# A block of channel mixing and routed experts on one core: six experts added by one-hot products, and both accumulators of three chunks added by TensorE

## The chip, the cores and the metric

One Trainium2 chip, one of its cores. The metric is the device time in microseconds (us) of the kernel, the median of several executions.

## The reference

The input x is 16 images of 128 channels by 16 x 16 pixels, float32. With a layer norm over channels `_ln_c` and one over a token `_ln_t` the reference computes

```
W = product of 32 Householder reflections of V       (128 x 128)
x = x + W @ _ln_c(x)                                 per pixel
t = tokens of x                                      (4096 tokens x 128)
h = _ln_t(t) @ W_router + b_router ; Sm = softmax(h) (4096 x 32)
for each expert e of 32: its 128 tokens with the largest Sm[:, e]
    act  = silu(tokens @ W_up[e // 4] + b_up[e // 4])      (128 x 341)
    Eout = act @ W_down[e] + b_down[e]                     (128 x 128)
    y[those tokens] += Sm[those tokens, e] * Eout
x = t + y, written back as images
```

A token can be chosen by any number of experts, from none to 32. The part that matters here is the last line of the loop, the sum of 32 x 128 weighted rows into 4096 token rows, and the final addition and transposition.

## The kernel before

Everything runs on one core, in five streams (SyncE, GpSimd, ScalarE, VectorE, TensorE) that are ordered by semaphores. Tokens are held in 8 chunks of 512 (`CH`), each of 4 tiles (`TPC`) of 128.

The first 60 us compute the mixing, the normalised tokens, the router's softmax and the threshold of each expert. SyncE stores the mixed tokens as the start of accumulator 0 in device memory (L418) and zeros as the start of accumulator 1 (L414). TensorE, ScalarE and VectorE then find the row numbers of each expert's 128 tokens (`find`, `token_number`, `idx`), and GpSimd gathers them, one indirect transfer for each expert (`gather`, L497).

The experts' two layers run on TensorE in nine units (`up` L1131 to L1136, `down` L1138 to L1151), with ScalarE's SiLU between them (L628). VectorE scales each expert's output into `eo` (L958), which shares its memory with the input buffer `X`.

The sum over experts is made in two ways. The outputs of the first 27 experts (`SCATTERED`) are added by GpSimd to rows in device memory by an indirect transfer with an addition, `scatter` (L501 to L508). They go by turns into two accumulators (`INTO`, L71), so that a scatter waits only for the earlier ones into the same accumulator (`s_sc`). The last one always goes into accumulator 0. The other five experts (`ON_PE`) are added by TensorE: VectorE builds for each a one-hot matrix of 128 slots by 4096 tokens in bf16, in four pieces of 1024 columns (`token_onehot`, L923 to L929), and TensorE multiplies it with the expert's output, which `split` (L931 to L938) cuts into three bf16 parts (`parts`). So each expert takes 3 parts x 8 chunks = 24 matmuls of 512 columns (L1167 to L1173). They accumulate in the eight PSUM banks, one bank for each chunk (`out_bank`, L379).

Three one-hot buffers (`HOTS`) lie in memory of down-projection weights that are used up (`hot`, L257). The one-hots of the first three of these experts are built between the scalings of experts 10 to 13, 17 to 20 and 25 to 28 (`HOT_AFTER`); those of the others are built at the end (L961 to L963), each when the products from the buffer's former content are done (`s_hotu`). `split` is called twice: ahead of the scaling of expert 29 for the first two experts, and after the last one for the other three. TensorE starts its products when all 32 outputs are scaled (L1166).

When all scatters are done, both accumulators are loaded, chunk by chunk, 256 KB each: accumulator 1 into `y1` by ScalarE's queue (L630 to L632), which waits for its own scatters only, and accumulator 0 into `y0` by SyncE's queue (L431 to L433). Here `y0`, `y1`, `ysum`, `yo` are the buffers `x1`, `xf`, `x1`, `X` (L253): the sum has the same memory as `y0`. Both loads of chunk g raise the same semaphore `s_y[g]`. VectorE adds y0 and y1 of each chunk (L965 to L967). TensorE adds the sum to the chunk's bank and transposes it at once, by four float32 matmuls with an identity (L1174 to L1178). In the profile a float32 matmul is two records, so a chunk is eight. ScalarE copies the bank to `yo` (L635), and SyncE stores it (L434 to L436); the stores stand behind the loads of `y0` on SyncE's queue.

Of the kernel before, what the change touches and what calls it, by code (L numbers as in the profile page):

```python
# [16 lines left out]
P = 128  # L17
CH = TOK // 512
TPC = 4
# [42 lines left out]

ON_PE = 5
SCATTERED = E - ON_PE
HOTS = 3
HOT_PARTS = 4
HOT_AFTER = (10, 17, 25)

# [46 lines left out]
def metaformer_block(nc, x, V, w_router, b_router, w_up, b_up, w_down, b_down, c32, c16, ch16, ccol, out):  # L117
# [7 lines left out]
    with ctx:  # L125
        def sb(name, shape, dt=f32):
            return ctx.enter_context(nc.sbuf_tensor(name, shape, dt))
# [4 lines left out]
        def sem(name):  # L132
            return ctx.enter_context(nc.semaphore(name))
# [5 lines left out]
        def c_(name, n=P):  # L139
            return k32[0:n, slice(*C32[name])]  # L140

        ident, centre = c_("ident"), c_("centre")
# [101 lines left out]
        zero = sb("zero", [P, 1024])  # L244
        slot_token = sb("slot_token", [P, ON_PE])

# [6 lines left out]
        y0, y1, ysum, yo = x1, xf, x1, X  # L253
# [3 lines left out]
        def hot(k):  # L257
            w = wdn[:, (k % HOTS) * 8:(k % HOTS + 1) * 8, :, :]
            return w.rearrange("p e j c -> p (e j c)").bitcast(bf16)


        rest = key[:, :, :].rearrange("p g n -> p (g n)")[:, 0:ON_PE * C].rearrange("p (k c) -> p k c", k=ON_PE)
        S16 = S[:, :, :].rearrange("p t e -> p (t e)").bitcast(bf16)
        parts = [S16[:, 0:ON_PE * C], S16[:, CH * P:CH * P + ON_PE * C], zero[:, :].bitcast(bf16)[:, 0:ON_PE * C]]
        parts = [t.rearrange("p (k c) -> p k c", k=ON_PE) for t in parts]

# [93 lines left out]
        s_hot = sem("token_onehot_ready")  # L360
        s_hotu = sem("token_onehot_used")
        s_sc = [sem(f"scattered{i}") for i in range(2)]
        s_y = [sem(f"y_loaded{g}") for g in range(CH)]
        s_ys = sem("y_summed")
        s_yT = sem("y_transposed")
        s_yo = sem("y_out_ready")
# [10 lines left out]
        acc_v = [a.rearrange("(p g u) c -> g p u c", g=CH, u=TPC) for a in acc]  # L377

        def out_bank(g):  # L379
            return (PZ[:, 0, :], PZ[:, 1, :], PT[:, 0, :], PT[:, 1, :], PM[:, 0, :], PM[:, 1, :], PZ[:, 2, :], PZ[:, 3, :])[g]  # L380
# [10 lines left out]
        def per_chunk(t, g):  # L391
            return t[:, g * TPC:(g + 1) * TPC, :]

        @block.sync
        def _(sp):
# [34 lines left out]
            sp.dma_start(columns, ccol.to_broadcast([P, TOK])).then_inc(s_col, 16)  # L430
            sp.wait_ge(s_sc[0], 16 * INTO.count(0))  # L431
            for g in range(CH):
                sp.dma_start(per_chunk(y0, g), acc_v[0][g]).then_inc(s_y[g], 16)  # L433
            for g in range(CH):  # L434
                sp.wait_ge(s_yo, g + 1)
                sp.dma_start(out_v[g // 2, g % 2], yo[:, g, :].rearrange("p (u n) -> p u n", u=TPC)).then_inc(s_out, 16)  # L436
# [85 lines left out]
        def _(a):  # L522
# [106 lines left out]
            a.wait_ge(s_rows_x, 16 * CH)  # L629
            a.wait_ge(s_sc[1], 16 * INTO.count(1))  # L630
            for g in range(CH):
                a.dma_start(per_chunk(y1, g), acc_v[1][g]).then_inc(s_y[g], 16)  # L632
            for g in range(CH):
                a.wait_ge(s_yT, g + 1)
                nc.scalar.activation(yo[:, g, :], out_bank(g), ACT.Copy).then_inc(s_yo, 1)  # L635
# [2 lines left out]
        def _(v):  # L638
# [212 lines left out]
            with v.If_ne(failed, 0):  # L851
# [13 lines left out]
                for j in range(FULL_EXP_ROUNDS):  # L865
                    f = 2.0 ** (2 ** (FULL_EXP_ROUNDS - 1 - j))
# [56 lines left out]
            def token_onehot(k, q):  # L923
                if k >= HOTS and q == 0:
                    v.wait_ge(s_hotu, k - HOTS + 1)
                n = TOK // HOT_PARTS
                r = slice(q * n, (q + 1) * n)
                nc.vector.tensor_scalar(hot(k)[:, r], columns[:, r], slot_token[:, k:k + 1], None, ALU.is_equal, ALU.add,  # L928
                                        accum_out=found_in[:, k * HOT_PARTS + q:k * HOT_PARTS + q + 1]).then_inc(s_hot, 1)  # L929

# [15 lines left out]
            for e in range(E):  # L946
                if e == HOT_AFTER[0]:
                    v.wait_ge(s_col, 16)
                for k, at in enumerate(HOT_AFTER):
                    if at <= e < at + HOT_PARTS:  # L950
                        token_onehot(k, e - at)
                if e == SCATTERED + ON_PE // 2:
                    v.wait_ge(s_rows_s, 16 * CH)
# [6 lines left out]
            split(ON_PE // 2, ON_PE)  # L960
            for k in range(HOTS, ON_PE):  # L961
                for q in range(HOT_PARTS):
                    token_onehot(k, q)  # L963

            for g in range(CH):  # L965
                v.wait_ge(s_y[g], 32)
                nc.vector.tensor_tensor(per_chunk(ysum, g), per_chunk(y0, g), per_chunk(y1, g), ALU.add).then_inc(s_ys, 1)  # L967

        @block.tensor
        def _(pe):  # L970
            mm = nc.tensor.matmul
# [53 lines left out]
            for g in range(CH + KEYS_LAG):  # L1025
                if g < CH:
# [3 lines left out]
                    for u in range(TPC):  # L1030
                        ins = mm(PZ[:, 2 * (g % 2) + u // 2, (u % 2) * W_:(u % 2 + 1) * W_], X[:, g, u * P:(u + 1) * P], stage_w[:, :],  # L1031
                                 start=True, stop=True)
# [61 lines left out]
            for g in range(GROUPS):  # L1094
                if g == 0:
                    pe.wait_ge(s_selT, 1)
                if g == GROUPS // 2:
                    pe.wait_ge(s_selp2, 1)
                ins = mm(PZ[:, g // 4, (g % 4) * P:(g % 4 + 1) * P], selT[:, g // 4, (g % 4) * P:(g % 4 + 1) * P], tri16,
                         start=True, stop=True)  # L1100
# [66 lines left out]
            for k in range(ON_PE):  # L1167
                pe.wait_ge(s_part, 1 if k < ON_PE // 2 else 2)
                pe.wait_ge(s_hot, HOT_PARTS * (k + 1))
                for j in range(3):  # L1170
                    for g in range(CH):
                        ins = mm(out_bank(g), parts[j][:, k, :], hot(k)[:, g * 512:(g + 1) * 512], start=(k == 0 and j == 0), stop=False)  # L1172
                ins.then_inc(s_hotu, 1)  # L1173
            for g in range(CH):  # L1174
                pe.wait_ge(s_ys, g + 1)
                for u in range(TPC):
                    ins = mm(out_bank(g)[:, u * P:(u + 1) * P], ysum[:, g * TPC + u, :], ident, start=False, stop=(u == TPC - 1))  # L1177
                ins.then_inc(s_yT, 1)  # L1178
# [19 lines left out]
```

## Time and profile before

| what | value |
|---|---|
| median of 3 runs | 188.58 us (188.14 to 191.13) |
| profiled execution, its own time | 190.06 us |
| span of the profiled execution | 188.0 us |
| mean granted TensorE clock | 0.815 |
| PE busy | 132.1 us (70%) |
| DVE busy | 99.9 us (53%) |
| ACT busy | 80.4 us (43%) |
| POOL busy | 107.0 us (57%) |
| all DMA | 28.37 MB, mean 151 GB/s |

The span runs from the first to the last instruction; the execution's own time is 2.06 us more. PE is TensorE, PEld its loading of weights, DVE is VectorE, ACT is ScalarE, POOL is GpSimd, SP is SyncE. Busy shares are means over the whole span. Times in rows are us from the start of the span unless they are marked ns; L506 is line 506 of the kernel. The trace names a buffer by its first name, without numbers: the loads of accumulator 0 are `x<-acc`, those of accumulator 1 `xf<-acc`, the adds `x<-x,xf`, the copies and stores `X<-PZ` and `out<-X`, and a one-hot is `wdn`.

### The profile page before, as it was taken

To read this page: it belongs to the slowest core of one execution; us is meant where nothing else is said; L and a number is where in the kernel's file an instruction comes from. 1 tells how busy PE (TensorE), PEld (TensorE's weight loads), DVE (VectorE), ACT (ScalarE), POOL (GpSimd) and SP (SyncE) were. 2 spreads that over 40 slices of the span, in tenths; PEclk is the share of its full clock that TensorE was granted. 3 is DMA by queue.
4 is the path that set the end of the run, shared out by engine and by line. 5 is a ranking of instruction groups with operands and counts; after the bars stand their busy time and mean duration, and the time that the engine had idled before them with its cause. 6 is when DMAs were issued, how large, how long until landed. Compare 5 with 4: busy or idle time off the path is not lost.

```text
span 188.0 us, 2417 instructions
## 1 busy us (share of the span) xinstructions
PE 132.1 (70%) x673; PEld 87.0 (46%) x673; DVE 99.9 (53%) x409; ACT 80.4 (43%) x290; POOL 107.0 (57%) x119
## 2 busy tenths in 40 slices
PE   0999973652321634568999999997699999600892
PEld 0556863540100512246666677766434444200892
DVE  1464998985578389801111955829917940000910
ACT  3167799554798277855555333540000000000252
POOL 2018668998632037877777777876687778700000
PEclk9999999576555555559999999999579999965588
DMA  4999999999966334322222224333343334389967
GB/s 89 302 327 322 290 292 244 224 400 320 246 186 189 91 126 167 73 67 55 70 70 70 56 49 36 36 31 28 28 42 28 31 28 42 28 231 344 363 183 234
DMA packets 33662, 28.37 MB, mean 151 GB/s; under 512 B 6832, under 2 KB 27376, under 8 KB 33520
## 3 DMA queue, kind: packets, MB, share of 16 engines
q1 hardware_dynamic: 26785, 21.70, 39.8%
q0 software_dynamic: 5424, 4.39, 16.2%
q10 hardware_dynamic: 1440, 2.13, 3.4%
q8 instruction: 5, 0.08, 0.2%
q14 instruction: 8, 0.07, 0.1%
HBM read 17.53 MB, written 10.68 MB: 150 GB/s over the span
## 4 chain that ended last, share of the span: by engine, by line
PE 37%; POOL 23%; DVE 13%; issue 12%; DMA 9%; ACT 4%; SPq 0%; POOLq 0%
POOL acc L506 10%; PE PT L1136 7%; PE PZ L1150 6%; PE PM L1136 6%; DMA acc<-X,idx 4%; POOL rs L467 4%; DMA x<-acc 3%; PE PZ L1177 3%; PE PM L1150 3%; POOL rs L460 3%; PE PT L983 3%; POOL act L473 2%; DVE junk L916 2%; POOL act L470 2%; DMA k<-in_const_f 2%
## 5 line engine op out<-in xcount | busy, mean ns | idle before, releaser
L506 POOL DMA_INDIRECT acc<-X,idx x27 | 42.0, 1556 | 13.9 <-issue 8.7
L497 POOL DMA_INDIRECT xg<-token_rows,idx x32 | 30.6, 955 | 20.4 <-DVE idx L913 11.9
L928 DVE TENSOR_SCALAR_CACHE_REDUCE wdn<-wide,slot_token 128x1024 bf16<-128x1024 f16 x20 | 25.0, 1273 | 5.7 <-PE PZ L1172 5.7
L635 ACT ACTIVATE X<-PZ 128x512 f32<-128x512 f32 x4 | 2.4, 597 | 52.1 <-PE PZ L1177 52.1
L1031 PE MATMUL PZ<-stage_w,X 128*128 128x192 f32 x64 | 16.0, 407 | 6.4 <-DVE act L757 5.9
L958 DVE TENSOR_SCALAR X<-PZ,xg 128x128 f32<-128x128 f32 x22 | 7.6, 349 | 21.3 <-PE PZ L1150 21.1
L1150 PE MATMUL PZ<-wdn,act 128*128 128x128 f32 x132 | 18.2, 284 | 1.0 <-DVE X L958 1.0
L1150 PEld LDWEIGHTS PZ<-wdn,act 128*128 128x128 f32 x132 | 16.6, 197 | 2.1 <-DVE X L958 1.4
L1031 PEld LDWEIGHTS PZ<-stage_w,X 128*128 128x128 f32 x64 | 13.2, 236 | 8.3 <-DVE act L757 7.5
L967 DVE TENSOR_TENSOR x<-x,xf 128x512 f32<-128x512 f32 x8 | 5.2, 693 | 21.5 <-DMA x<-acc 21.5
L1136 PE MATMUL PT<-xgT,wup 128*128 128x512 f32 (+3 forms) x28 | 14.5, 602 | 2.0 <-ACT xgT L619 2.0
L628 ACT ACTIVATE act<-PT,bup 128x512 f32<-128x512 f32 (+3 forms) x14 | 9.0, 640 | 13.7 <-PE PT L1136 13.7
L1177 PE MATMUL PZ<-k,x 128*128 128x128 f32 x32 | 5.7, 353 | 11.4 <-DVE x L967 11.4
L1136 PE MATMUL PM<-xgT,wup 128*128 128x512 f32 (+3 forms) x26 | 12.9, 578 | 0.7 <-ACT xgT L619 0.6
L1172 PE MATMUL PZ<-wdn,S 128*128 128x512 bf16 x40 | 12.3, 413 | 1.0 <-DVE X L958 1.0
L628 ACT ACTIVATE act<-PM,bup 128x512 f32<-128x512 f32 (+3 forms) x13 | 8.3, 636 | 10.2 <-PE PM L1136 10.2
L557 ACT ACTIVATE act<-act,mn 128x32 f32<-128x32 f32 x32 | 9.8, 308 | 5.8 <-DVE mn L761 5.8
L1113 PE MATMUL PZ<-cum,onehot 32*128 32x129 f16 x32 | 6.0, 266 | 7.7 <-DVE idx L913 4.4
L720 DVE SCALAR_TENSOR_TENSOR x<-PZ,rs,xg 128x128 f32<-128x128 f32 x32 | 9.0, 343 | 3.8 <-PE PZ L1031 2.4
L1177 PEld LDWEIGHTS PZ<-k,x 128*128 128x128 f32 x32 | 5.4, 262 | 11.9 <-DVE x L967 11.9
L467 POOL TENSOR_TENSOR rs<-ve,mhalf 128x4 f32<-128x4 f32 x8 | 8.1, 1007 | 3.4 <-DVE ve L742 3.3
L589 ACT ACTIVATE xf<-x,shift,rs 128x128 f32<-128x128 f32 x24 | 9.4, 478 | 0.0
(178 smaller groups left out, 276.8 us busy)
## 6 DMA issues: line engine op xcount, KB each, us to landing
X<-in_x SPq DMA_DIRECT2D x8, 256.0 KB, 5.2
acc<-zero SPq DMA_DIRECT2D x4, 512.0 KB, 6.1
acc<-x SPq DMA_DIRECT2D x8, 256.0 KB, 5.2
token_rows<-xf SPq DMA_DIRECT2D x8, 256.0 KB, 2.3
xf<-acc ACTq DMA_DIRECT2D x8, 256.0 KB, 5.1
x<-acc SPq DMA_DIRECT2D x8, 256.0 KB, 6.7
out<-X SPq DMA_DIRECT2D x8, 256.0 KB, 2.4
wup<-in_L_ffn_W_up SPq DMA_DIRECT2D x1, 1364.0 KB, 7.8
```

The source lines that it names most:

```text
L467: link(nc.gpsimd.tensor_tensor(rs2[:, g, :], ve2[:, g, :], mhalf[:, :], ALU.pow))
L497: nc.gpsimd.indirect_dma_start(out=xg[:, e, :], out_offset=None, in_=rows[:, :], in_offset=bass.IndirectOffsetOnAxis(ap=idx[:, e:e + 1], a ...
L506: nc.gpsimd.indirect_dma_start(out=acc[i][:, :], out_offset=bass.IndirectOffsetOnAxis(ap=idx[:, e:e + 1], axis=0), in_=eo[:, e, :], in_off ...
L557: ins = nc.scalar.activation(pr[:, g, u, :], lg[:, g, u, :], ACT.Exp, bias=mn[:, g, u:u + 1], scale=-1.0, accum_out=sm[:, g, u:u + 1])
L589: ins = nc.scalar.activation(xf[:, t, :], x1[:, t, :], ACT.Identity, bias=shift2[:, g, u:u + 1], scale=rs2[:, g, u:u + 1])
L628: nc.scalar.activation(act[0:fn, k % 2, j, 0:n * P], src, ACT.Silu, bias=bup[0:fn, j, e0 // PER:e0 // PER + 1]).then_inc(s_act, 1)
L928: nc.vector.tensor_scalar(hot(k)[:, r], columns[:, r], slot_token[:, k:k + 1], None, ALU.is_equal, ALU.add, accum_out=found_in[:, k * HOT_ ...
L1031: ins = mm(PZ[:, 2 * (g % 2) + u // 2, (u % 2) * W_:(u % 2 + 1) * W_], X[:, g, u * P:(u + 1) * P], stage_w[:, :], start=True, stop=True)
L1136: mm(dst, wup[:, e0 // PER, f0:f0 + fn], xgT[:, k % 2, 0:n * P], start=True, stop=True).then_inc(s_up, 1)
L1150: ins = mm(down_bank(e), act[0:rows_, k % 2, j, q * P:(q + 1) * P], w, start=(j == 0), stop=(j == 2))
L1172: ins = mm(out_bank(g), parts[j][:, k, :], hot(k)[:, g * 512:(g + 1) * 512], start=(k == 0 and j == 0), stop=False)
L1177: ins = mm(out_bank(g)[:, u * P:(u + 1) * P], ysum[:, g * TPC + u, :], ident, start=False, stop=(u == TPC - 1))
```

## The change

`ON_PE` goes from 5 to 6, so 26 experts are scattered, 13 into each accumulator, and one expert more is added by one-hot products. Its one-hot is the sixth, built at the end like the fourth and fifth. The first `split` now takes three experts and so does the second.

The two loads of a chunk get semaphores of their own. For chunks 0 to 2 (`DIRECT`) VectorE adds nothing. TensorE adds accumulator 1 by four identity matmuls each for these three chunks, right after the one-hot products, and later accumulator 0 in the place where it read the sum. `ysum` and `y0` are the same memory, so the matmul's text is unchanged. For the other five chunks VectorE sums as before.

```diff
@@ -62,9 +62,10 @@
 
 
 
-ON_PE = 5
+ON_PE = 6
 SCATTERED = E - ON_PE
 HOTS = 3
+DIRECT = 3
 HOT_PARTS = 4
 HOT_AFTER = (10, 17, 25)
 
@@ -360,7 +361,8 @@
         s_hot = sem("token_onehot_ready")
         s_hotu = sem("token_onehot_used")
         s_sc = [sem(f"scattered{i}") for i in range(2)]
-        s_y = [sem(f"y_loaded{g}") for g in range(CH)]
+        s_y0 = [sem(f"y0_loaded{g}") for g in range(CH)]
+        s_y1 = [sem(f"y1_loaded{g}") for g in range(CH)]
         s_ys = sem("y_summed")
         s_yT = sem("y_transposed")
         s_yo = sem("y_out_ready")
@@ -430,7 +432,7 @@
             sp.dma_start(columns, ccol.to_broadcast([P, TOK])).then_inc(s_col, 16)
             sp.wait_ge(s_sc[0], 16 * INTO.count(0))
             for g in range(CH):
-                sp.dma_start(per_chunk(y0, g), acc_v[0][g]).then_inc(s_y[g], 16)
+                sp.dma_start(per_chunk(y0, g), acc_v[0][g]).then_inc(s_y0[g], 16)
             for g in range(CH):
                 sp.wait_ge(s_yo, g + 1)
                 sp.dma_start(out_v[g // 2, g % 2], yo[:, g, :].rearrange("p (u n) -> p u n", u=TPC)).then_inc(s_out, 16)
@@ -629,7 +631,7 @@
             a.wait_ge(s_rows_x, 16 * CH)
             a.wait_ge(s_sc[1], 16 * INTO.count(1))
             for g in range(CH):
-                a.dma_start(per_chunk(y1, g), acc_v[1][g]).then_inc(s_y[g], 16)
+                a.dma_start(per_chunk(y1, g), acc_v[1][g]).then_inc(s_y1[g], 16)
             for g in range(CH):
                 a.wait_ge(s_yT, g + 1)
                 nc.scalar.activation(yo[:, g, :], out_bank(g), ACT.Copy).then_inc(s_yo, 1)
@@ -962,8 +964,9 @@
                 for q in range(HOT_PARTS):
                     token_onehot(k, q)
 
-            for g in range(CH):
-                v.wait_ge(s_y[g], 32)
+            for g in range(DIRECT, CH):
+                v.wait_ge(s_y0[g], 16)
+                v.wait_ge(s_y1[g], 16)
                 nc.vector.tensor_tensor(per_chunk(ysum, g), per_chunk(y0, g), per_chunk(y1, g), ALU.add).then_inc(s_ys, 1)
 
         @block.tensor
@@ -1171,8 +1174,15 @@
                     for g in range(CH):
                         ins = mm(out_bank(g), parts[j][:, k, :], hot(k)[:, g * 512:(g + 1) * 512], start=(k == 0 and j == 0), stop=False)
                 ins.then_inc(s_hotu, 1)
+            for g in range(DIRECT):
+                pe.wait_ge(s_y1[g], 16)
+                for u in range(TPC):
+                    mm(out_bank(g)[:, u * P:(u + 1) * P], y1[:, g * TPC + u, :], ident, start=False, stop=False)
             for g in range(CH):
-                pe.wait_ge(s_ys, g + 1)
+                if g < DIRECT:
+                    pe.wait_ge(s_y0[g], 16)
+                else:
+                    pe.wait_ge(s_ys, g - DIRECT + 1)
                 for u in range(TPC):
                     ins = mm(out_bank(g)[:, u * P:(u + 1) * P], ysum[:, g * TPC + u, :], ident, start=False, stop=(u == TPC - 1))
                 ins.then_inc(s_yT, 1)
```

## Rows read from the trace of the kernel before

**Rows 1.** The chain of waits from 155 us on: start us, us, what.
```profile
160.31 0.69 issue
...
163.00 4.59 DMA acc<-X,idx
...
167.60 6.05 DMA x<-acc
...
173.67 0.70 DVE x L967
...
180.89 1.79 PE PM L1177 x16
...
184.50 0.60 ACT X L635
```

**Rows 2.** L506, the 27 scatters.
```profile
DMA to landing us min/median/max: 3.2/3.3/4.6
```

**Rows 3.** GpSimd's timeline: start us, us, what [idle before <- until].
```profile
128.25 1.55 POOL L506 DMA_INDIRECT acc<-X,idx  x1 [1.50 <-DVE X L958]
...
142.16 1.55 POOL L506 DMA_INDIRECT acc<-X,idx  x1 [0.30 <-issue]
...
153.03 1.55 POOL L506 DMA_INDIRECT acc<-X,idx  x1 [1.10 <-DMA acc<-X,idx]
...
163.00 1.55 POOL L506 DMA_INDIRECT acc<-X,idx  x1 [0.45 <-issue]
```

**Rows 4.** Windows: us, busy us (records) of PE PEld DVE ACT POOL, PEclk, DMA share, GB/s.
```profile
139.00:163.00 24.00, 24.00 (x111) 10.64 (x109) 9.77 (x16) 0.00 (x0) 17.80 (x13) 1.00 0.35 31
163.00:166.30 3.30, 0.01 (x1) 0.00 (x0) 0.00 (x0) 0.00 (x0) 1.55 (x1) 1.00 0.63 72
...
174.40:180.00 5.60, 5.58 (x26) 5.58 (x27) 4.55 (x7) 1.25 (x3) 0.00 (x0) 0.50 0.83 303
...
179.00:182.00 3.00, 3.00 (x25) 3.00 (x24) 0.09 (x1) 1.37 (x3) 0.00 (x0) 0.84 0.43 137
182.00:186.00 4.00, 2.46 (x23) 2.27 (x21) 0.00 (x0) 2.21 (x4) 0.00 (x0) 1.00 0.96 276
165.00:177.00 12.00, 2.58 (x12) 2.58 (x13) 3.15 (x5) 0.47 (x1) 0.00 (x0) 0.55 1.00 328
```

**Rows 5.** Timeline of all engines from 132 us: splits, first products, a build.
```profile
132.44 0.29 DVE L935 CAST S<-X 128x256 bf16<-128x256 f32 x1
...
133.56 0.43 DVE L938 TENSOR_TENSOR zero<-key,S 128x256 bf16<-128x256 f32 x1
...
134.80 0.58 DVE L935 CAST S<-X 128x384 bf16<-128x384 f32 x1
...
135.78 1.06 PE L1172 MATMUL PT<-wdn,S 128*128 128x512 bf16 x2
...
136.40 0.56 DVE L938 TENSOR_TENSOR zero<-key,S 128x384 bf16<-128x384 f32 x1
136.63 1.06 PE L1172 MATMUL PM<-wdn,S 128*128 128x512 bf16 x2
...
142.33 1.28 DVE L928 TENSOR_SCALAR_CACHE_REDUCE wdn<-wide,slot_token 128x1024 bf16<-128x1024 f16 x1 [5.37 <-PE PZ L1172]
```

**Rows 6.** Timeline of all engines from 174 us: identity products, adds.
```profile
174.42 3.78 PE L1177 MATMUL PZ<-k,x 128*128 128x128 f32 x16 [11.41 <-DVE x L967]
174.54 4.55 DVE L967 TENSOR_TENSOR x<-x,xf 128x512 f32<-128x512 f32 x7 [0.17 <-DMA x<-acc]
```

**Rows 7.** L632, the first three loads of the second accumulator.
```profile
DMA to landing us min/median/max: 3.5/3.7/3.9
```

**Rows 8.** L433, the last load of the first accumulator.
```profile
L433 SPq DMA_DIRECT2D x<-acc x1: 535/535/535, 171.7 to 171.7; - x1
...
DMA to landing us min/median/max: 6.7/6.7/6.7
```

**Rows 9.** L436, the eight stores.
```profile
DMA to landing us min/median/max: 2.3/2.4/2.5
```

## The prediction

> **What bounds the kernel now.** I read the chain of waits over the last 33 us first [rows 1]. It shows three owners in turn: GpSimd's scatters, the loads of the two accumulators, and then TensorE's identity products with one copy and one store behind them. Everything the change touches lies in this stretch, so a part is worth what it takes off this chain and nothing more.
>
> The scatters run as two interleaved chains, one per accumulator. A scatter waits until the last one into the same accumulator has landed: 3.3 us in the median [rows 2] and 0.69 us of issue behind it [rows 1] make 4.0 us for two. On GpSimd's timeline [rows 3] the starts go from 153.03 to 163.00 in five intervals, 1.99 us each, against 1.55 us for the instruction alone. So the landing sets this pace, and one scatter fewer takes about 2.0 us off.
>
> From 139 us to 163 us TensorE streams products of one-hots without a gap at granted clock 1.00: 24.00 us for 111 records, 0.216 us each [rows 4]. Its first ones, near 136 us, took 0.85 us for two, 0.43 us each [rows 5]: the lower of its two levels, 1.2 GHz. From 163.0 to 174.4 it has nothing to do. The granted clock is still 1.00 until 166.3 and is 0.50 in the first 5.6 us of the identity products [rows 4]. Two chunks of these, sixteen records, take 3.78 us at the low clock [rows 6] and 1.79 us at the high one [rows 1]: 1.89 and 0.89 us a chunk.
>
> The 16 loads of the sum move at DMA share 1.00 between 165 and 177 us; then the share falls to 0.43 from 179 to 182 us, where the stores wait for TensorE, and is 0.96 in the last stretch, where stores alone run [rows 4]. That last number decides my forecast: the stores now leave at TensorE's pace of 0.89 us a chunk, and at that pace they already fill the transfers.
>
> **The change part by part.**
>
> *One scatter fewer (26).* Takes 2.0 us off the last landing of the first accumulator (five intervals in 9.97 us [rows 3]). The last scatter still overlaps the first loads of the other accumulator and lands in 4.59 us [rows 1]; nothing there changes.
>
> *One more expert's one-hots on VectorE: 4 more builds.* One is 1.28 us [rows 5], 5.1 us in all. For slot 5 they come after the products of k=2, at about 153 us, and VectorE has nothing else to do until its first add at 173.67 [rows 1]; TensorE asks for them at about 163.6 us. Nothing waits for them directly. But do they slow the scatters? During the builds of k=3 and k=4 five intervals took 10.87 us (142.16 to 153.03) and behind them 9.97 us (153.03 to 163.00) [rows 3]: 0.9 us for eight builds. Bounds for four: 0, as some scatters under builds keep the short pace, and 1.2 us, which is the longest idle time in front of a scatter (1.50 us before the one at 128.25) less the usual 0.30 [rows 3]. I take 0.4 us, half of 0.9.
>
> The Trainium skill (SBUF — State Buffer, Who interferes with whom) says that GpSimd is shut out of the shared port by VectorE's two-port modes, and that the `tensor_scalar` form which also writes its accumulator has none of these. These builds are that form; by that rule the term is 0 and the forecast 0.4 us lower. The rows above show a longer spacing under the builds; what causes it they don't show.
>
> *Split of the experts' outputs.* The first split now takes three experts, as the second does: 134.80 to 136.96 is 2.16 us, against 132.44 to 133.99, 1.55 us [rows 5]. It stands on VectorE ahead of the last three outputs, for which TensorE's first product waits, so the products begin 0.6 us later, near 135.6 us.
>
> *24 more products.* 3 parts by 8 chunks, at 0.216 us: 5.2 us. Products end at 163.0 + 0.6 + 5.2 = 168.8 us. Now this lies under the waiting of 11.4 us. Bounds: before, products were slow for the 4.0 us from 135 to 139 us, which cost 2.0 us; if it is twice as long, they end at 170.8 us, and if they are never slow, at 166.8 us. I take 168.8 us.
>
> *Second accumulator's chunks 0 to 2 on TensorE.* 12 identity products, three chunks at 0.89 us: 2.7 us, 168.8 to 171.5 us. Their loads are issued from 164.30 and land within 3.5 to 3.9 us [rows 7]; moved up by 1.6 us, they are there at 167.4 at the latest. No wait is added. The separate semaphores of the two loads cost VectorE one wait more for each of five chunks, no instruction that shows.
>
> *First accumulator's chunks.* The load lands 6.05 us after its issue at 167.60 [rows 1]. With the last scatter 2.0 - 0.4 = 1.6 us earlier, chunk 0 lands at 172.05. It needs no add: the 0.75 us from 173.67 to the first product at 174.42 [rows 1, 6] are gone. TensorE has been busy until 171.5, so its clock is still high: eight chunks by 0.89 us are 7.1 us and end at 179.2 against 184.48, 5.3 us earlier. VectorE's add for chunk 3 is ready at 172.05 + 3 x 0.68 + 0.75 = 174.8 us and TensorE comes to it at 174.7: no wait that counts (seven adds take 4.55 us [rows 6], 0.65 us each, under 0.89).
>
> *Stores.* Here part of those 5.3 us is lost. Stores stand behind the loads of the first accumulator on SyncE's queue. The last load was issued at 171.7 and took 6.7 us [rows 8], landing at 178.4, so now at 176.8; from 173.65 that is 0.68 us a chunk. The first store is issued at 172.05 + 0.95 + 0.60 = 173.6, so three or four are queued when the loads end, and from there transfers set the pace: 8 x 0.89 = 7.1 us gives 183.9, if a backlog moves at the share of 0.96; with the share of 1.00 seen for the loads it is 0.86 us each, 183.7. Before, the last store was issued behind the last copy (184.50 + 0.60 [rows 1]) and took 2.4 us [rows 9], landing at 187.5, 0.45 us before the end of the span. New span: 183.8 + 0.45, so 184.2 us, 3.8 us less.
>
> **Sum.** -2.0 (scatter) + 0.4 (builds) - 2.2 (from the landing of the last load to the end of the span it was 188.0 - 178.4 = 9.6 us and is 184.2 - 176.8 = 7.4, as the hole in the transfers is gone) = -3.8 us. Against the profiled execution's own 190.06 us that is 186.3; it lay 1.5 us above the median of the runs shown, 188.58, so against this 184.8 us, 2.0% less. This is just where a measurement begins to tell: about 2% is what it can tell from no change.
>
> **Rivals.**
>
> A, the forecast: the transfers bound the tail, 184.8 us (183.9 to 185.6 with the bounds of the builds and of a store). Chance 0.50.
>
> B, TensorE's pace stays the bound, because stores pass beside the loads. Last store at 179.2 + 0.6 = 179.8, landing 2.4 us later, span 182.7, 5.3 us less: 183.3 us. For it, landings of the stores grow only from 2.3 to 2.5 us over eight of them [rows 9]. Against it: share 0.96 at that same pace. Chance 0.16.
>
> C, TensorE's clock is low again when chunk 0 of the first accumulator lands, for instance as products end early and a gap opens. Then its pace is that of before and only the scatter's 1.6 us and the add's 0.8 us come off: 186.2 us. Against it: the estimated gap is 0.6 us, and after the gap from 163.0 the clock held until 166.3 [rows 4]. Chance 0.12.
>
> D, the builds take back what the scatter gives, or the removed scatter's place is filled by a slow landing: only the tail's 2.2 us is left, 186.4 us. Chance 0.16.
>
> E, slower: the products don't hold the high clock. Place: products of k=0 to 5. Price: 0.213 us for each product at 0.50. It decides from the point where products end later than 184.5 - 7.1 - 2.7 = 174.7 us, that is 5.9 us or 27 slow ones beyond those counted. If half of the 144 are slow instead of the ten now, 62 x 0.213 = 13.2 us, 7.3 us past that point, about 188.6 + 7.3 = 196 us. Against it: clock 1.00 throughout 24 us of the same products in the same order. Chance 0.06.
>
> The Trainium skill (TensorE: Matmul & The Clock Gate, A second HAM failure mode: psum-queue depth-cycling) says that bf16 products of 512 columns which go round the banks can make the clock swing; that is this loop's form, and by it E would be the likely case. The trace does not agree: no drop in 111 records.
>
> That the change doesn't do what it says I exclude: the buffer that TensorE reads as the sum is the one that the first accumulator is loaded into, so for chunks 0 to 2 it holds that load.
>
> **Chances and range.** Faster by over 2% (under 184.8): half of A short of a little, 0.24, all of B, 0.16, and small parts of C and D with shorter landings, 0.06: 0.46. Slower by over 2%: E less its mild forms, 0.04. Within 2%: 0.50. The range goes from 183.2, which takes in most of B, to 187.0, which takes in C and D.
>
> **What would show it.** 26 scatters, the last starting near 161.4. Products ending near 169 with clock 1.00 to the end of TensorE's work, and no gap over 1 us before the first accumulator's chunks; eight chunks in about 7.1 us. Landings of the stores growing well over 2.4 us, and a share near 1.00 without a hole between 165 and 183 us (A); landings at 2.4 us throughout mean B. A fall of the clock after 168 us means C; scatter intervals over 2.1 us after 153 us mean D. I am wrong if products end after 172 us, or if stores do not queue.

## The result and the profile after

The changed kernel took 186.36 us in the median of 10 runs (184.61 to 187.03), the kernel before 189.54 us in 10 runs (188.14 to 191.13). The ratio is 0.982, 95% interval 0.977 to 0.987: 1.8% less, and not clearly more or less than 2%. Ratios, here and below, leave out the few executions that lie over 1.5% above the fastest of their kernel; medians take all. The profiled execution of the changed kernel took 186.67 us with a span of 184.6 us, 3.4 us less than the 188.0 us before; 3.8 had been forecast. The medians lie 3.2 us apart.

The view to read first is again the chain of waits. These are its shares by engine, from the page of the changed kernel:

```profile
PE 56%; DVE 17%; POOL 13%; issue 6%; ACT 4%; DMA 2%; SPq 0%; POOLq 0%; DVEq 0%
```

And this is the chain in order of time from the first one-hot product on (start us, us, what), beside [rows 1]:

```profile
137.84 1.01 PE PZ L1175 x2
...
170.38 0.43 PE PZ L1175 x2
170.81 1.78 PE PZ L1180 x16
172.60 0.89 PE PT L1180 x8
173.49 1.79 PE PZ L1187 x16
...
178.85 1.80 PE PZ L1187 x16
...
180.67 0.60 ACT X L637
```

Scatters and loads, which owned the chain from 155 to 173.67 us, are gone from it. The chain follows waits of engines back; that a store waits its turn in the transfers does not show in it. TensorE runs from 137.84 to 180.65 without a wait: one-hot products (L1175), three chunks of the second accumulator (L1180), eight chunks of the first (L1187), each chunk 0.89 us. What followed the last chunk before, a copy and a store, follows it now.

The windows say the same of the clock and the transfers. Columns: stretch and length; busy us and records of PE, PEld, DVE, ACT, POOL; granted TensorE clock; DMA share; GB/s. They answer to [rows 4].

```profile
84.00:90.00 6.00, 5.53 (x18) 3.85 (x17) 0.00 (x0) 3.07 (x7) 4.54 (x5) 0.50 0.27 67
...
137.80:141.40 3.60, 3.56 (x9) 1.32 (x10) 1.87 (x4) 0.00 (x0) 3.03 (x2) 0.50 0.41 36
141.40:170.80 29.40, 29.40 (x139) 13.44 (x137) 14.66 (x24) 0.00 (x0) 15.59 (x11) 1.00 0.50 94
170.80:180.70 9.90, 9.84 (x89) 9.64 (x87) 3.22 (x5) 4.21 (x8) 0.00 (x0) 1.00 1.03 350
...
178.00:183.00 5.00, 2.64 (x24) 2.44 (x22) 0.00 (x0) 2.38 (x4) 0.00 (x0) 1.00 0.97 284
```

The clock stays at 1.00 through the identity products, where it was 0.50 for 5.6 us. The hole in the transfers (0.43 from 179 to 182 us) is gone. The prediction had not looked at the stretch of the first of these lines. There the kernel before had this,

```profile
84.00:90.00 6.00, 5.30 (x28) 3.63 (x28) 0.70 (x2) 2.82 (x7) 4.67 (x5) 0.97 0.26 68
```

clock 0.97 and 28 records against 0.50 and 18. Nothing that the change touches runs there, and the same happens without the change: in the two profiled executions of the kernel before with fill products at its end (below) the clock rose near 89.6 us, and in that of seven experts at 84.5. In this execution the experts' stage got its clock later, so its last unit came later: the scaling of its first output began at 128.34 and not at 126.12, and the first one-hot product at 137.84 and not at 134.97.

The first load of the first accumulator (L435), the eight stores (L438) and the last store, in time from issue to landing; beside [rows 8, 9]:

```profile
DMA to landing us min/median/max: 6.6/6.6/6.6
```

```profile
DMA to landing us min/median/max: 2.9/3.2/3.3
```

```profile
L438 SPq DMA_DIRECT2D out<-X x1: 373/373/373, 181.3 to 181.3; - x1
...
DMA to landing us min/median/max: 2.9/2.9/2.9
```

The load was issued at 165.93 and landed at 172.5, while TensorE came to it at 173.5: for the first time the data waits for TensorE. The last of the eight loads was issued at 170.3 and landed 6.8 us later, at 177.1. The stores do queue (3.2 us in the median against 2.4); the last one takes 0.5 us more than before and lands at 184.2.

GpSimd's timeline near its end, beside [rows 3]:

```profile
152.12 1.55 POOL L508 DMA_INDIRECT acc<-X,idx  x1 [0.33 <-issue]
155.36 1.55 POOL L508 DMA_INDIRECT acc<-X,idx  x1 [1.69 <-DMA acc<-X,idx]
...
161.38 1.55 POOL L508 DMA_INDIRECT acc<-X,idx  x1 [0.51 <-issue]
```

The last scatter starts at 161.38, 1.62 us earlier than before, in spite of one interval of 3.24 us. Over all of them, the first starts at 109.23 (108.94 before), and 25 intervals take 52.15 us where 26 took 54.06. Long intervals stand in both: 3.24 and 2.50 us here, 3.05 and 2.66 before.

### The profile page after: what moved, and what is told of

The parts are those of the page before. It is cut to its first block, busy times and chain, and to the rows that moved or that the text cites. A ratio compares the mean times of both kernels' runs of the same rounds, so it can differ in the third digit from the quotient of the medians.

```text
span 184.6 us, 2522 instructions
## 1 busy us (share of the span) xinstructions
PE 137.5 (74%) x721; PEld 90.2 (49%) x721; DVE 103.2 (56%) x414; ACT 80.5 (44%) x290; POOL 105.5 (57%) x118
## 4 chain that ended last, share of the span: by engine, by line
PE 56%; DVE 17%; POOL 13%; issue 6%; ACT 4%; DMA 2%; SPq 0%; POOLq 0%; DVEq 0%
PE PZ L1175 9%; PE PT L1139 7%; PE PM L1139 6%; PE PZ L1153 6%; PE PT L1175 4%; PE PM L1175 4%; POOL rs L469 4%; PE PM L1153 3%; POOL rs L462 3%; PE PT L986 3%; DVE wdn L930 3%; POOL act L475 2%; PE PZ L1187 2%; PE PT L1128 2%; DVE junk L918 2%
## 5 line engine op out<-in xcount | busy, mean ns | idle before, releaser
L508 POOL DMA_INDIRECT acc<-X,idx x26 | 40.4, 1555 | 13.6 <-issue 7.5
L499 POOL DMA_INDIRECT xg<-token_rows,idx x32 | 30.5, 954 | 20.4 <-DVE idx L915 11.9
L930 DVE TENSOR_SCALAR_CACHE_REDUCE wdn<-wide,slot_token 128x1024 bf16<-128x1024 f16 x24 | 29.9, 1272 | 5.8 <-PE PZ L1175 5.8
L1034 PE MATMUL PZ<-stage_w,X 128*128 128x192 f32 x64 | 14.7, 382 | 6.9 <-DVE act L759 6.5
L1153 PEld LDWEIGHTS PZ<-wdn,act 128*128 128x128 f32 x132 | 17.2, 203 | 2.1 <-DVE X L960 1.4
L1034 PEld LDWEIGHTS PZ<-stage_w,X 128*128 128x128 f32 x64 | 12.5, 225 | 8.3 <-DVE act L759 7.5
L1175 PE MATMUL PZ<-wdn,S 128*128 128x512 bf16 x48 | 14.2, 401 | 1.6 <-DVE X L960 1.6
L1139 PE MATMUL PM<-xgT,wup 128*128 128x512 f32 (+3 forms) x26 | 13.8, 617 | 0.5 <-ACT xgT L621 0.5
L970 DVE TENSOR_TENSOR x<-x,xf 128x512 f32<-128x512 f32 x5 | 3.2, 692 | 14.4 <-DMA x<-acc 14.4
L1025 PE MATMUL PM<-k,S 128*128 128x128 f32 x8 | 3.4, 421 | 8.3 <-ACT key L568 6.5
L986 PE MATMUL PT<-k,X 128*128 128x128 f32 x32 | 8.9, 381 | 0.0
```

Of the source, the lines that this page charges most:

```text
L499: nc.gpsimd.indirect_dma_start(out=xg[:, e, :], out_offset=None, in_=rows[:, :], in_offset=bass.IndirectOffsetOnAxis(ap=idx[:, e:e + 1], a ...
L508: nc.gpsimd.indirect_dma_start(out=acc[i][:, :], out_offset=bass.IndirectOffsetOnAxis(ap=idx[:, e:e + 1], axis=0), in_=eo[:, e, :], in_off ...
L986: ins = nc.tensor.transpose(PT[:, g % 2, u * P:(u + 1) * P], X[:, g, u * P:(u + 1) * P], ident)
L1139: mm(dst, wup[:, e0 // PER, f0:f0 + fn], xgT[:, k % 2, 0:n * P], start=True, stop=True).then_inc(s_up, 1)
L1153: ins = mm(down_bank(e), act[0:rows_, k % 2, j, q * P:(q + 1) * P], w, start=(j == 0), stop=(j == 2))
```

## The experiments

Two theories were tried. The forecast says that the transfers bound the tail: from the landing of the last load on, eight stores at 0.89 us each. The theory from the profile after says that TensorE's own stream sets the end: when its one-hot products end, then 11 chunks of 0.89 us. Ratios are against the kernel before in the same rounds; its median there was 188.49 us for the first four kernels, 189.49 for the 48 fill products and the stores by ScalarE, and 188.74 for the rest.

| kernel | median us (runs) | ratio, 95% interval |
|---|---|---|
| six experts, three chunks direct (the change) | 185.24 (4) | 0.983 (0.976 to 0.990) |
| six, none direct | 185.94 (4) | 0.986 (0.980 to 0.991) |
| six, one direct | 185.59 (4) | 0.980 (0.972 to 0.989) |
| five, three direct | 186.73 (10) | 0.990 (0.986 to 0.995) |
| before, 48 fill products | 188.76 (10) | 0.998 (0.994 to 1.002) |
| before, 40 fill products | 188.80 (10) | 1.000 (0.996 to 1.004) |
| six, three direct, stores by ScalarE | 186.88 (10) | 0.989 (0.984 to 0.993) |
| six, three direct, filled before the experts | 186.31 (6) | 0.988 (0.983 to 0.993) |
| the same, one direct | 186.49 (7) | 0.987 (0.982 to 0.992) |
| seven, three direct | 190.53 (4) | 1.011 (1.005 to 1.017) |

### The change again, and its halves

```diff
-DIRECT = 3
+DIRECT = 0        # second kernel;  DIRECT = 1 in the third;  ON_PE = 5 with DIRECT = 3 in the fourth
```

> The changed kernel itself, as the partner of the three beside it on one chip. Theory: 3.2 us less than the kernel before, and its time moves with the place where TensorE's clock rises in the experts' stage, since the products then end between 169 and 171 us and are late by up to 1 us for the first accumulator. Rival (the transfers alone bound the tail): the landing of the last load and 8 stores of 0.89 us set the end whatever TensorE does.

> Six experts by products, VectorE sums all eight chunks. Theory: the sixth expert does nearly all of it, since the products cover the wait and keep the clock at 1.00 while TensorE waits some 2 to 4 us: first identity product 0.75 us after the first load, eight chunks in 7.1 us, within 0.5 us of the changed kernel. Rival (the direct chunks are what keeps the clock high): the clock falls to 0.50 in the gap, the first three chunks take 1.9 us each, and 2 to 3 us of the gain are gone.

> Only chunk 0 is added by TensorE. Theory that TensorE is what is late (products end late, then 2.7 us of the second accumulator): the first store is issued up to 0.9 us earlier than with three chunks, and the span is shorter by as much where the clock rose late. Rival (transfers bound the tail): the stores queue longer and the end is the same within 0.3 us.

> The other half alone: five experts by products, 27 scatters, three chunks direct. Theory: products end near 163 to 165 us, the clock is at 0.50 when the second accumulator comes at 168 us, and its 12 products take 5 us at that level, so the clock rises only near or after the first accumulator's chunks: 0.8 to 2.5 us less than before. Rival (the gain is the scatter alone): no change within 0.5 us.

The changed kernel's median lies 3.25 us under that of the kernel before, as expected. The three kernels with six experts can't be told apart by their times. Five experts with three direct chunks gain 1.0%, six experts without direct chunks 1.4%, both together 1.7 to 1.8% in the two measurements. So each half gains alone. That the direct chunks add anything to six experts is not shown (0.983 against 0.986), nor, with intervals of this width, whether the halves overlap or add up.

Without direct chunks TensorE does stand still, as its timeline shows:

```profile
171.86 1.16 PE L1187 MATMUL PZ<-k,x 128*128 128x128 f32 x8 [1.60 <-DVE x L970]
173.40 1.16 PE L1187 MATMUL PZ<-k,x 128*128 128x128 f32 x8 [0.38 <-DVE x L970]
```

and the windows over that gap and behind it:

```profile
170.20:171.80 1.60, 0.06 (x1) 0.00 (x0) 0.69 (x1) 0.00 (x0) 0.00 (x0) 1.00 0.98 324
171.80:180.40 8.60, 7.94 (x64) 7.37 (x64) 4.46 (x8) 4.24 (x8) 0.00 (x0) 1.00 1.05 358
```

The clock stayed at 1.00 without any direct chunk, so here the sixth expert's products keep it up, as its expectation said. The eight chunks took 8.5 us (171.86 to 180.3) and not the 7.1 of the expectation, as the first ones wait for sums.

With one direct chunk TensorE had its last chunk done at 178.5, and at 179.9 in the changed kernel beside it. Here the last store (issued at 179.2) shows what is behind TensorE:

```profile
L438 SPq DMA_DIRECT2D out<-X x1: 372/372/372, 179.2 to 179.2; - x1
...
DMA to landing us min/median/max: 3.8/3.8/3.8
```

3.8 us against 2.9 beside it and 2.4 before: TensorE is early by 1.4 us, 0.9 of that goes into the longer landing of the last store, and the span was 183.4 us against 183.9. The transfers were no longer full in the last 2 us before it landed:

```profile
180.00:181.00 1.00, 0.00 (x0) 0.00 (x0) 0.00 (x0) 0.00 (x0) 0.00 (x0) 1.00 0.97 299
181.00:182.00 1.00, 0.00 (x0) 0.00 (x0) 0.00 (x0) 0.00 (x0) 0.00 (x0) 1.00 0.39 123
```

What held this store is not shown. The expectation had named 0.9 us less for the one theory and the same end within 0.3 us for the other; 0.5 us lies between them.

With five experts the second accumulator comes to an idle TensorE:

```profile
167.32 2.89 PE L1180 MATMUL PZ<-k,xf 128*128 128x128 f32 x16 [2.28 <-DMA xf<-acc]
170.00 1.89 PE L1180 MATMUL PT<-k,xf 128*128 128x128 f32 x8
173.22 2.05 PE L1187 MATMUL PZ<-k,x 128*128 128x128 f32 x16 [1.33 <-DMA x<-acc]
```

It waits 2.28 us, then 1.33 us. The clock, contrary to the expectation, was still 1.00 when the second accumulator came at 167.3. It fell at 168.3 and was back at 171.7, ahead of the first accumulator's chunks; over the whole stretch it is the 0.85 of the first line here. The second line is the row that corrects my price of a store, as its stores queued while the loads ended:

```profile
163.00:174.20 11.20, 7.58 (x42) 5.99 (x41) 0.00 (x0) 0.00 (x0) 1.07 (x1) 0.85 0.89 278
178.00:182.00 4.00, 2.69 (x25) 2.49 (x23) 0.47 (x1) 2.39 (x4) 0.00 (x0) 1.00 1.13 340
```

340 GB/s at share 1.13 is 0.77 us for 256 KB, and the landings agree: the last load landed at 177.7 and the eighth store at 183.9, 6.2 us for eight. The 0.96 at 276 GB/s of [rows 4] was no limit: there the stores landed in 2.4 us and left at TensorE's pace.

With the landing of the last load and the end of TensorE's last chunk, both bounds can be worked out for each profiled execution. By the transfers, as in the forecast, the end is the last load's landing and 7.1 + 0.45 us. By TensorE it is the end of its last chunk and 3.5 us, as in the kernel before (0.6 for the copy, 2.4 for the store, 0.45 for the rest).

| profiled execution | last load landed | last chunk done | by transfers | by TensorE | span |
|---|---|---|---|---|---|
| before | 178.4 | 184.5 | 186.0 | 188.0 | 188.0 |
| the change | 177.1 | 180.65 | 184.7 | 184.1 | 184.6 |
| the change again | 176.1 | 179.9 | 183.7 | 183.4 | 183.9 |
| six, none direct | 176.9 | 180.3 | 184.5 | 183.8 | 184.7 |
| six, one direct | 175.6 | 178.5 | 183.2 | 182.0 | 183.4 |
| five, three direct | 177.7 | 180.7 | 185.3 | 184.2 | 184.4 |
| before, 40 fill products | 179.0 | 182.0 | 186.6 | 185.5 | 186.2 |
| six, three direct, filled | 176.1 | 180.7 | 183.7 | 184.2 | 184.3 |
| seven, three direct | 175.8 | 184.1 | 183.4 | 187.6 | 187.7 |

In seven of the nine the larger of the two sums is the span to about 0.2 us. In the other two the stores went faster than 0.89 us, and the span is 0.9 and 0.4 us under the transfers' sum. In the changed kernel the two sums lie 0.6 us apart, and the span is at the transfers' one. So the two bounds lie close together there, and its trace alone does not say which of them set the end.

### Does a build on VectorE slow the scatters?

```diff
-            for k in range(HOTS, ON_PE):
-                for q in range(HOT_PARTS):
-                    token_onehot(k, q)
```

in the first kernel (slots 3 and 4 use the one-hots of 0 and 1, so the rows of the last two experts go to wrong tokens), and in the second each of these eight builds is made once more into a spare buffer.

> The kernel before without the eight builds for slots 3 and 4: their products read the one-hots of slots 0 and 1, so the rows of the last two experts go to wrong tokens; this part of the computation is left out. If builds slow the scatters by 0.1 us each, the starts of the scatters from the 17th to the 27th come 0.9 us closer together, 20.0 us instead of 20.8. If they don't (the accumulator form shuts nobody out), the long interval near 150 us is there all the same.

> The kernel before with each of the last eight builds made a second time into a spare buffer that nobody reads, 8 x 1.27 us more on VectorE between 142 and 163 us. If a build costs the scatters 0.1 us, the last ten intervals take 0.9 us more, 21.7 us; if not, they stay at 20.8 us within the 0.5 us by which single intervals differ.

GpSimd's timelines, 17th and 27th scatter, with the builds left out and then doubled:

```profile
141.29 1.55 POOL L506 DMA_INDIRECT acc<-X,idx  x1 [0.40 <-issue]
...
161.57 1.55 POOL L506 DMA_INDIRECT acc<-X,idx  x1 [0.63 <-issue]
```

```profile
142.02 1.55 POOL L509 DMA_INDIRECT acc<-X,idx  x1 [0.67 <-DMA acc<-X,idx]
...
162.09 1.55 POOL L509 DMA_INDIRECT acc<-X,idx  x1 [0.34 <-issue]
```

and VectorE's busy time meanwhile, none with the builds left out, and doubled:

```profile
141.00:162.50 21.50, 18.78 (x31) 1.00 0.36 32
```

Each ran once with a profile, in 189.38 and 187.83 us. Ten intervals took 20.28 us without any work on VectorE and 20.07 us with VectorE 87% busy; in the kernel before they took 20.84 us, and in the two with fill products below, which make the same eight builds, 20.16 and 20.04 us. So builds do not slow the pace. The first expectation would have had the long interval near 150 us without builds too, and it was not there; by that run alone the builds could be its cause. What speaks against it is that builds as they were, and doubled, ran without it three times. What made that stretch longer was one landing that came late (3.9 us, an interval of 2.66 us); the changed kernel has an interval of 3.24 us and the doubled one none over 2.3. Why single landings come late was not tried.

### What is the clock worth by itself?

```diff
+            for i in range(FILLER):
+                mm(out_bank(i % CH), filler[:, 0:P], filler[:, :], start=False, stop=False)
             for g in range(CH):
                 pe.wait_ge(s_ys, g + 1)
```

> The kernel before (five experts, VectorE adds all chunks, 27 scatters) with 48 products of zeros by zeros behind the one-hot products, 10.4 us at 0.216 us, so that TensorE is busy while it waits for the accumulators. Theory: the clock is 1.00 when the first sum comes, the eight chunks take 7.1 us instead of 10.0, TensorE ends 2.9 us earlier, and the span is 2 to 2.9 us shorter, without a scatter or an add less. Rival (the transfers bound the tail at 0.89 us a store): TensorE ends earlier, the stores queue, and 1 us or less comes off.

> The kernel before with 40 products of zeros in place of 48, which end 1.7 us earlier, near 172 to 174 us, so that they don't stand ahead of the first sum. Theory: clock 1.00 and eight chunks in 7.1 us from about 173 to 174.5 us, TensorE ends 2 to 2.9 us earlier than before, the span is 1.3 to 2.5 us shorter. Rival (the clock is worth nothing, as transfers bound): within 0.5 us of before.

Neither gained anything: 0.998 and 1.000. The first fill ended at 175.3 us, after the first sum, since its products too had ended later than in [rows 4]; that was a fault of the experiment. The second shows what the clock alone runs into:

```profile
173.21 1.16 PE L1184 MATMUL PZ<-k,x 128*128 128x128 f32 x8
174.98 1.16 PE L1184 MATMUL PZ<-k,x 128*128 128x128 f32 x8 [0.60 <-DVE x L971]
176.23 2.17 PE L1184 MATMUL PT<-k,x 128*128 128x128 f32 x16
```

A chunk takes 0.89 us now, but the first four start 1.0 to 1.8 us apart, as the sums come no faster. The clock should be worth more where the loads are ahead of TensorE, as they are behind six experts' products. The expectation of 1.3 to 2.5 us was wrong. The profiled spans, 186.7 and 186.2 us, would have suggested a gain; the timed runs don't. The kernel before's profiled execution, 190.06 us, was one of its longer ones. Counted from the issue of the first load of the first accumulator, the end came after 19.7 us in the second kernel (166.50 to 186.2) and after 20.4 in the kernel before (167.60 to 188.0): 0.7 us, about the most that the interval of 1.000 allows.

### Order in the queue

```diff
                 nc.scalar.activation(yo[:, g, :], out_bank(g), ACT.Copy).then_inc(s_yo, 1)
+                a.wait_ge(s_yo, g + 1)
+                a.dma_start(out_v[g // 2, g % 2], yo[:, g, :].rearrange(...)).then_inc(s_out, 16)
```

with the stores gone from SyncE.

> The changed kernel with the eight stores issued by ScalarE behind its copies, so that they stand behind no load of the first accumulator on a queue. Theory (TensorE's pace bounds the tail, order in the queue costs nothing): same within 0.5 us of the changed kernel, the first store lands before the last load, and the loads land later. Rival (a queue in order holds the stores back): the first stores land 1 to 2 us earlier and the span is shorter by up to 0.5 us.

Ratio 0.989, its profiled span 184.7 us: not told apart from the changed kernel, and no gain. But the edit costs something itself. ScalarE now issues a store (0.38 us) between two copies (0.60 us), and its copies start 1.07 us apart in the median where they had started 0.89 apart; the last one began at 181.37, 0.7 us after TensorE's last chunk. A gain from the order in the queue could be hidden by that, so whether the order costs anything stays open.

### More products, and an earlier clock

```diff
-ON_PE = 6
+ON_PE = 7
```

> Seven experts by products, 25 scatters, three chunks direct. Theory: accumulators come 2 us earlier than with six, but the products end 5.2 us later, near 176 us, the identity products of 11 chunks end near 185.8, and the span is near 189 us: no faster than before. Rival (scatters are what counts): another 2 us less, near 182.6.

It is 1.1% slower than before. TensorE's timeline:

```profile
174.12 1.95 PE L1180 MATMUL PZ<-k,xf 128*128 128x128 f32 x16
...
176.79 1.95 PE L1187 MATMUL PZ<-k,x 128*128 128x128 f32 x16
...
182.15 1.95 PE L1187 MATMUL PZ<-k,x 128*128 128x128 f32 x16
```

and the first load of the first accumulator:

```profile
L435 SPq DMA_DIRECT2D x<-acc x1: 332/332/332, 163.7 to 163.7; - x1
...
DMA to landing us min/median/max: 5.4/5.4/5.4
```

That load lands at 169.1, and its products start at 176.79, 7.7 us later. In this execution the clock had come early in the experts' stage (0.96 from 84 to 90 us), and still the seventh expert costs TensorE more than GpSimd saves. The span of 187.7 us is TensorE's sum in the table above, 4.3 us over that of the transfers.

The last two kernels run products of a constant tile in TensorE's idle time ahead of the experts, to have the clock up when they start:

```diff
             for e in range(E):
                 find(e)
+                mm(PM[:, 0, 0:P], warm16[:, 0:P], warm16[:, 0:P], start=True, stop=True)
...
             gathered_transpose(0)
+            for _ in range(4):
+                mm(PM[:, 0, :], warm16[:, 0:P], warm16[:, :], start=True, stop=True)
             up(0)
```

> The changed kernel with products of a constant tile that nobody reads in TensorE's idle time ahead of the experts: one of 128 columns behind each of the 32 lookups and four of 512 columns in the 2 us before the first expert. Theory (TensorE is now what is late, and the place where its clock rises in the experts' stage sets when its products end): the clock rises before or at the first expert near 81 us, the one-hot products end near 168 us in place of 170.8, and the span is 0.9 to 1.5 us shorter than the changed kernel's, near 0.976 of before. Rival (transfers bound the tail): the products end earlier and the span is the same within 0.3 us.

> As the warmed kernel, with only chunk 0 added by TensorE. Theory: TensorE is free 1.8 us earlier, near 169 us, ahead of the first load of the first accumulator, so the direct chunks cost nothing either way and the time is that of the warmed kernel within 0.5 us, near 0.976 of before. Rival (TensorE still late): another 0.5 to 0.9 us less.

The fill did not do its work. Windows of the first:

```profile
66.00:80.00 14.00, 12.73 (x58) 5.88 (x58) 11.84 (x72) 9.71 (x45) 8.82 (x9) 0.50 0.39 123
80.00:87.00 7.00, 6.80 (x21) 3.40 (x20) 1.57 (x11) 4.21 (x13) 5.28 (x6) 0.50 0.24 65
87.40:130.00 42.60, 42.17 (x241) 29.11 (x242) 18.67 (x42) 19.48 (x32) 32.48 (x28) 1.00 0.32 51
```

TensorE was busy for 12.73 of 14 us, and the clock stayed at 0.50 until 87.4. That is 2.8 us earlier than the 90.2 of the changed kernel, but the first expert's first matmul, behind the fill products, began at 83.78 and not at 81.71. So the one-hot products ended at 170.88, as in the changed kernel, and not at 168. But its scatters ran through without a late landing, and that makes it a test of the two theories. First and last load of the first accumulator, issued at 163.14 and 167.66, and the last store:

```profile
DMA to landing us min/median/max: 6.1/6.1/6.1
```

```profile
DMA to landing us min/median/max: 8.4/8.4/8.4
```

```profile
L441 SPq DMA_DIRECT2D out<-X x1: 372/372/372, 181.4 to 181.4; - x1
...
DMA to landing us min/median/max: 2.5/2.5/2.5
```

and the chain in order of time:

```profile
170.88 1.78 PE PZ L1188 x16
...
173.56 1.79 PE PZ L1195 x16
...
178.92 1.80 PE PZ L1195 x16
```

The first accumulator began to land at 169.2, 3.3 us ahead of the changed kernel's 172.5, and was complete at 176.1, 1.0 us ahead. TensorE's stream is the same to 0.1 us (170.88, 173.56, 178.92 against 170.81, 173.49, 178.85), and so is the end: span 184.3 against 184.6. By the transfers, eight stores from 176.1 on and 0.45 us, it would have been 183.7 at 0.89 us each, and 182.7 at 0.77. So here TensorE's stream sets the end, and with the last store landing in 2.5 us nothing queues any more. Whether an earlier clock in the experts' stage shortens the kernel stays open, as these products brought it only together with a later start.

The kernel with one direct chunk and the same fill ended within the same interval. Its profiled execution was the longest of its seven (189.34 us), and I take no time from it, only what it shows of the clock:

```profile
170.00:172.10 2.10, 0.25 (x3) 0.06 (x1) 0.00 (x0) 0.00 (x0) 0.00 (x0) 1.00 1.00 347
...
173.60:180.40 6.80, 6.18 (x29) 6.18 (x30) 4.37 (x7) 2.13 (x4) 0.00 (x0) 0.50 0.75 258
```

TensorE waited 1.90 us for the first load and 0.92 us more ahead of its second chunk, and the clock was 0.50 for 6.8 us, where it had stayed at 1.00 with waits of 1.60 and 0.38 us above. Two more direct chunks would have filled 1.8 us of the first wait. That they would have kept the clock is argued, not shown.

## Why the prediction came out

The forecast was 184.8 us against 188.58, 2.0% less; measured is 1.8% less, and the span of the profiled executions is 3.4 us shorter where 3.8 was worked out. The range held the time. In absolute terms 186.36 us is 1.6 us over the forecast, and most of that is the level it started from: ten runs of the kernel before have their median at 189.54 and not at 188.58 us. Two steps on the way missed, the builds and the end of the products, and the reason given for the pace of the stores does not hold.

*One scatter fewer, 2.0 us.* Right: 1.99 us an interval, and the last scatter started 1.62 us earlier.

*Builds, 0.4 us.* Wrong: no run shows a cost. Left out and doubled they gave 20.28 and 20.07 us for ten intervals. I had read one late landing under the builds as their effect. The Trainium skill (SBUF — State Buffer, Who interferes with whom) says that this accumulating form of `tensor_scalar` has no two-port mode that would shut GpSimd out, and both runs agree. That the sum of 1.6 us came out all the same is luck: the late landings of the two executions are different ones and nearly cancel, and the first scatter happened to start 0.29 us later.

*Products end at 168.8 us.* They ended at 170.8, at my upper bound, but not for the reason of that bound. The price per product, 0.216 us, and the clock of 1.00 held for 29.4 us. Rival E did not show in any run. The Trainium skill (TensorE: Matmul & The Clock Gate, A second HAM failure mode: psum-queue depth-cycling) describes a swing of the clock for products that go round the banks where TensorE idles briefly between groups of them; here it was busy for 29.40 of 29.40 us, and no swing showed. What I missed is upstream: the experts' stage started its high clock at 84 us in one execution and at 90 us in another, its last unit came 2.2 us later, and this time the lag reached the end of the products, as TensorE had no slack left.

*Second accumulator's chunks.* Right: 2.7 us for three, no wait.

*First accumulator's chunks.* Clock and price right, 7.2 us for eight. That TensorE waits for the first load was wrong in this execution: the load landed at 172.5 (172.05 had been forecast), TensorE came at 173.5, and the last chunk ended at 180.65 where 179.2 had been forecast.

*Stores.* The size came out, the reason did not. The last load landed at 177.1 (forecast 176.8), the last store at 184.2, 7.1 us later as forecast; landings grew to 3.3 us and the share stayed near 1.00, the signs that were named for A. That TensorE was 1.4 us late cost little, since its own bound, rival B, lay 1.5 us under A's: it moved from 182.7 to 184.1, still 0.5 us under the span. But I took a share of 0.96 for a full queue and so 0.89 us for the least time of a store, and with five experts and three direct chunks queued stores took 0.77 us. Since 0.89 us is also the pace at which TensorE hands out chunks, A's sum and TensorE's can't be separated in the changed kernel. When the loads came 1.0 us earlier with the same stream of TensorE, the end came 0.3 us earlier, at TensorE's sum; when TensorE came 1.4 us earlier, the end came 0.5 us earlier. So both share in it. Why the queued stores of the changed kernel did not catch up at 0.77 us stays open.

*Rivals C and D.* The clock did not fall in the changed kernel, nor with six experts and no direct chunk. It fell behind waits of 2.28 us with five experts and 1.90 us with one direct chunk in the execution of 189.34 us, so C was a real risk; that the direct chunks remove it is argued. D's first mechanism showed in no run, its second (a slow landing) was there, with 1.3 us, but the kernel before had such landings too.

## What to carry to other kernels

When a wait is filled with work moved from another engine, look at which engine is late afterwards: six experts here used up TensorE's 11 us of waiting, and a seventh made the kernel 1.1% slower. A share of DMA time near 1 is no proof of a limit; check the time from issue to landing before taking the pace of a producer for the speed of the transfers. Work out the end by each bound for every trace that you have, as one trace in which two bounds coincide decides nothing. And what stands upstream of a wait that is removed, such as the moment at which the clock rises, can reach the end from then on.

## What the runs showed of the hardware

TensorE's granted clock stayed at 0.50 while the engine was busy for 12.73 of 14 us with small products, and for 6.80 of the next 7 us, and rose at 87.4; without these products it rose between 84 and 90 us as well. Queued stores of 256 KB moved at 340 GB/s at share 1.13 in one execution, and at 284 GB/s at share 0.97 in the changed kernel's, where each took about 3 us to land. A scatter lands in 3.3 us in the median, but in 11 of 14 profiled executions one or two ahead of the last took 3.9 to 4.9 us.
